# Edge sums of a graph network: the attention logit as a maximum of two sums accumulated by TensorE, and the rows signalled ahead of the copy of marks

### What is the reference?

```python
# layer 0 (edge list plus one loop per node)
e = jax.nn.leaky_relu(a_src[src] + a_dst[dst], NEG_SLOPE)      # slope 0.2
emax = jax.ops.segment_max(e, dst, num_segments=N)
ex = jnp.exp(e - emax[dst])
denom = jax.ops.segment_sum(ex, dst, num_segments=N)
alpha = ex / denom[dst]
agg = jax.ops.segment_sum(alpha[:, None] * xp[src], dst, num_segments=N)
...
# layer 1, eight heads
e = jax.nn.leaky_relu(a1[src] + a2[dst], negative_slope=ALPHA)  # slope 0.2
m = jax.ops.segment_max(e, dst, num_segments=n)
ex = jnp.exp(e - m[dst])
s = jax.ops.segment_sum(ex, dst, num_segments=n)
alpha = ex / s[dst]
msg = ft[src] * alpha[:, :, None]
out = jax.ops.segment_sum(msg, dst, num_segments=n)
```

### Which lines change?

ScalarE signals `ready` before the copy of marks and not after it. The two values that a node contributes are replaced, once per layer, by `reach - top` and `0.2 * reach - top`. TensorE adds the three bf16 pieces itself: three matmuls with 2H columns accumulate where one with 6H columns stood, so 12 per step instead of 4. VectorE reads the two sums from PSUM, adds the source's part to each, and after marking takes the maximum. The clamp at zero leaves VectorE's chain: the weight is clamped at 1 within the weighing instruction, and in the denominators of layer 1 ScalarE computes `exp(-relu(-z))` in two instructions.

```diff
@@ -611,7 +611,6 @@
         oneT = sb("_oneT", [P, 2, BLOCK], BF16)
         parts = sb("_parts", [P, NT, 3 * 2 * H], BF16)
         stage = sb("_stage", [P, 4, 3 * 2 * H], BF16)
-        near = sb("_near", [128, 2, BW, 2 * H])
         if H == 1:
             won = sb("_won", [128, 2, BW, P])
         else:
@@ -619,13 +618,14 @@
         ident = sb("_ident", [128, 128], BF16)
         flat = msg[:, :, :, :].rearrange("p a w x -> p (a w x)") if H > 1 else None
         early = (won if H == 1 else msg)[0:P, :, :, :].rearrange("p a w x -> p (a w x)")
-        rest = early[:, 0:NT * 2 * H].rearrange("p (t x) -> p t x", t=NT)
+        rest, whole = [early[:, i * NT * 2 * H:(i + 1) * NT * 2 * H].rearrange("p (t x) -> p t x", t=NT) for i in range(2)]
         z = sb("_z", [128, 2, BW, H])
         y = sb("_y", [128, 2, BW, H])
+        below = sb("_below", [128, 2, BW, H])
         gathered = [sem(f"_gathered{r}") for r in range(R)]
-        landed, freed, split, split_chain, marked, turned, kept, scored, zchain, zed, exped, weighed, summed, added = [
-            sem(n) for n in ("_landed", "_freed", "_split", "_split_chain", "_marked", "_turned", "_kept", "_scored", "_zchain", "_zed",
-                             "_exped", "_weighed", "_summed", "_added")]
+        landed, freed, split, split_chain, marked, turned, kept, scored, branched, zed, exped, bounded, weighed, summed, added = [
+            sem(n) for n in ("_landed", "_freed", "_split", "_split_chain", "_marked", "_turned", "_kept", "_scored", "_branched", "_zed",
+                             "_exped", "_bounded", "_weighed", "_summed", "_added")]
         ends_set, laid, ready = sem("_ends_set"), sem("_laid"), sem("_ready")
         side = side_of(c)
         if H == 1:
@@ -638,7 +638,7 @@
         turn_bank, sum_banks = m.bank[0], m.bank[2:4]
         ends = m.bank[6][:, 0:NBLK * BW]
         wts = m.bank[6][:, NBLK * BW:NBLK * BW + 2 * BW * H].rearrange("p (s w h) -> p s w h", s=2, w=BW)
-        scores_of = [m.bank[1][:, i * BW * 6 * H:(i + 1) * BW * 6 * H].rearrange("p (w x) -> p w x", w=BW) for i in (0, 1)]
+        scores_of = [m.bank[1][:, i * BW * 2 * H:(i + 1) * BW * 2 * H].rearrange("p (w x) -> p w x", w=BW) for i in (0, 1)]
 
         def valid(p):
             return 0 <= p < STEPS
@@ -706,10 +706,11 @@
                 def scores(p):
                     pe.wait_ge(kept, p + 1)
                     if p >= 1:
-                        pe.wait_ge(zchain, 4 * p - 3)
+                        pe.wait_ge(branched, 2 * p)
                     for w in range(BW):
-                        ins = pe.matmul(scores_of[p % 2][:, w, :], oneT[:, p % 2, w * 128:(w + 1) * 128],
-                                        stage[:, p % 4, :], start=True, stop=True)
+                        for c in range(3):
+                            ins = pe.matmul(scores_of[p % 2][:, w, :], oneT[:, p % 2, w * 128:(w + 1) * 128],
+                                            stage[:, p % 4, c * 2 * H:(c + 1) * 2 * H], start=(c == 0), stop=(c == 2))
                     ins.then_inc(scored, 1)
 
                 def turn(p):
@@ -751,9 +752,11 @@
                         if p >= 2:
                             a.wait_ge(weighed, p - 1)
                         a.activation(wts[:, p % 2, :, :], z[:, p % 2, :, :], ACT.Exp).then_inc(exped, 1)
+                        a.activation(below[:, p % 2, :, :], z[:, p % 2, :, :], ACT.Relu, scale=-1.0).then_inc(bounded, 1)
                         if p >= 2:
                             a.wait_ge(summed, p - 1)
-                        a.activation(msg[:, p % 2, :, D:D + H], z[:, p % 2, :, :], ACT.Exp).then_inc(laid, 1)
+                        a.wait_ge(bounded, p + 1)
+                        a.activation(msg[:, p % 2, :, D:D + H], below[:, p % 2, :, :], ACT.Exp, scale=-1.0).then_inc(laid, 1)
 
                 def keep(p):
                     tile = tile_of(p)
@@ -771,11 +774,11 @@
                     side.scalar(a, i)
                     if valid(i - 3):
                         expose(i - 3)
-                    if valid(i):
-                        keep(i)
                     if valid(i - 2):
                         a.wait_ge(landed, landed_of(i - 2))
                         a.sem_inc(ready, 1)
+                    if valid(i):
+                        keep(i)
 
             @block.vector
             def _(v):
@@ -786,12 +789,14 @@
                     k.link(v.tensor_tensor(self_z[:, :, :], m.acc[:, :, D:D + 1], m.adm[:, :, 0:1], ALU.add))
                     k.link(v.scalar_tensor_tensor(self_z[:, :, :], self_z[:, :, :], SLOPE, self_z[:, :, :], ALU.mult, ALU.max))
                     v.tensor_tensor(self_z[:, :, :], self_z[:, :, :], m.adm[:, :, 1:2], ALU.subtract).then_inc(self_zed, 1)
-                whole = m.adm[:, :, 0:2 * H]
+                reach, top = m.adm[:, :, 0:H], m.adm[:, :, H:2 * H]
                 piece = [parts[:, :, i * 2 * H:(i + 1) * 2 * H] for i in range(3)]
                 k = Chain(v, split_chain, 0)
                 k.link(v.tensor_copy(ident[:, :], m.ident[:, :]))
-                k.link(v.tensor_copy(piece[0], whole))
-                k.link(v.tensor_tensor(rest[:, :, :], whole, piece[0], ALU.subtract))
+                k.link(v.tensor_tensor(whole[:, :, 0:H], reach, top, ALU.subtract))
+                k.link(v.scalar_tensor_tensor(whole[:, :, H:2 * H], reach, SLOPE, top, ALU.mult, ALU.subtract))
+                k.link(v.tensor_copy(piece[0], whole[:, :, :]))
+                k.link(v.tensor_tensor(rest[:, :, :], whole[:, :, :], piece[0], ALU.subtract))
                 k.link(v.tensor_copy(piece[1], rest[:, :, :]))
                 k.link(v.tensor_tensor(rest[:, :, :], rest[:, :, :], piece[1], ALU.subtract))
                 v.tensor_copy(piece[2], rest[:, :, :]).then_inc(split, 1)
@@ -820,36 +825,30 @@
                     if H == 1:
                         if p >= 2:
                             v.wait_ge(summed, p - 1)
-                        v.tensor_tensor(won[:, p % 2, :, :], one[:, p % O, :, :], wts[:, p % 2, :, :].to_broadcast([128, BW, P]),
-                                        ALU.mult).then_inc(weighed, 1)
+                        v.scalar_tensor_tensor(won[:, p % 2, :, :], wts[:, p % 2, :, :].to_broadcast([128, BW, P]), 1.0,
+                                               one[:, p % O, :, :], ALU.min, ALU.mult).then_inc(weighed, 1)
                     else:
-                        v.tensor_tensor(msg[:, p % 2, :, 0:D].rearrange("p w (h x) -> p w h x", h=H),
-                                        rows_of(p, 0, D).rearrange("p w (h x) -> p w h x", h=H),
-                                        wts[:, p % 2, :, :].unsqueeze(3).to_broadcast([128, BW, H, D // H]),
-                                        ALU.mult).then_inc(weighed, 1)
+                        v.scalar_tensor_tensor(msg[:, p % 2, :, 0:D].rearrange("p w (h x) -> p w h x", h=H),
+                                               wts[:, p % 2, :, :].unsqueeze(3).to_broadcast([128, BW, H, D // H]), 1.0,
+                                               rows_of(p, 0, D).rearrange("p w (h x) -> p w h x", h=H),
+                                               ALU.min, ALU.mult).then_inc(weighed, 1)
 
                 for i in range(STEPS + 5):
                     p, p3, p5 = i, i - 3, i - 5
                     zq, yq = z[:, p3 % 2, :, :], y[:, p3 % 2, :, :]
                     if valid(p3):
+                        here = rows_of(p3, D, D + H)
+                        v.wait_ge(ready, p3 + 1)
                         v.wait_ge(scored, p3 + 1)
-                        v.tensor_reduce(near[:, p3 % 2, :, :], scores_of[p3 % 2].rearrange("p w (c x) -> p w x c", c=3),
-                                        AX.X, ALU.add).then_inc(zchain, 1)
+                        if H > 1 and p3 >= 2:
+                            v.wait_ge(laid, p3 - 1)
+                        v.tensor_tensor(zq, here, scores_of[p3 % 2][:, :, 0:H], ALU.add).then_inc(branched, 1)
+                        v.scalar_tensor_tensor(yq, here, SLOPE, scores_of[p3 % 2][:, :, H:2 * H], ALU.mult, ALU.add).then_inc(branched, 1)
                     if valid(p):
                         mark(p)
                     if valid(p3):
-                        here = rows_of(p3, D, D + H)
-                        v.wait_ge(ready, p3 + 1)
-                        v.wait_ge(zchain, 4 * p3 + 1)
-                        if H > 1 and p3 >= 2:
-                            v.wait_ge(laid, p3 - 1)
-                        v.tensor_tensor(zq, here, near[:, p3 % 2, :, 0:H], ALU.add).then_inc(zchain, 1)
-                        v.wait_ge(zchain, 4 * p3 + 2)
-                        v.scalar_tensor_tensor(yq, zq, SLOPE, zq, ALU.mult, ALU.max).then_inc(zchain, 1)
-                        v.wait_ge(zchain, 4 * p3 + 3)
-                        v.tensor_tensor(zq, yq, near[:, p3 % 2, :, H:2 * H], ALU.subtract).then_inc(zchain, 1)
-                        v.wait_ge(zchain, 4 * p3 + 4)
```

(3 more changed lines are left out.)

### What did one profiled run look like?

How to read it: one execution, slowest core, us unless ns; L and a number is a source line. 1 busy time by engine, 2 the same in 40 slices (tenths; PEclk the granted TensorE clock), 3 DMA queues, 4 the chain that set the end, 5 groups by cost and what they waited for, 6 DMA issues and landing times. The chain is left out here.

```text
span 1867.8 us, 33348 instructions
## 1 busy us (share of the span) xinstructions
PE 1521.4 (81%) x9468; PEld 1263.8 (68%) x9468; DVE 1155.1 (62%) x3311; ACT 657.8 (35%) x2160; POOL 1009.5 (54%) x1093
## 2 busy tenths in 40 slices
PE   4488888898898968999936886988888867899991
PEld 4355656687775657999923775766666646799991
DVE  7586767775686663221174887878888888521214
ACT  4432222234324553333324434543322326423230
POOL 4577775777771002555403777777777722255540
PEclk9698998899999989999967999999999995999995
DMA  7533333333331055666563344444343302677667
GB/s 143 146 106 106 106 103 83 106 107 108 106 107 29 1 187 175 211 214 215 167 158 98 109 110 109 109 110 110 108 110 110 108 16 85 215 209 216 208 191 216
DMA packets 148022, 244.17 MB, mean 131 GB/s; under 512 B 53398, under 2 KB 83397, under 8 KB 147587
## 3 DMA queue, kind: packets, MB, share of 16 engines
q0 software_dynamic: 48384, 134.19, 25.8%
q1 hardware_dynamic: 97335, 106.27, 19.5%
q10 hardware_dynamic: 2124, 1.54, 0.4%
HBM read 210.48 MB, written 31.21 MB: 129 GB/s over the span
## 5 line engine op out<-in xcount | busy, mean ns | idle before, releaser
L683 POOL DMA_INDIRECT es_rows<-table,eall x784 | 746.0, 952 | 336.8 <-issue 235.6
L703 PE MATMUL bank<-es_msg,es_one 128*125 128x264 f32 x976 | 254.9, 406 | 87.0 <-DVE es_msg L826 87.0
L703 PE MATMUL bank<-es_rows,es_won 128*125 x976 | 261.7, 414 | 70.2 <-DVE es_won L823 69.8
L766 ACT ACTIVATE es_oneT<-bank 125x512 bf16<-125x512 f32 x244 | 145.3, 596 | 372.7 <-PE bank L722 370.8
L703 PEld LDWEIGHTS bank<-es_msg,es_one 128*125 128x125 f32 x976 | 177.1, 191 | 123.3 <-DVE es_msg L826 95.8
L703 PEld LDWEIGHTS bank<-es_rows,es_won 128*125 128x125 f32 x976 | 185.0, 200 | 104.0 <-issue 76.7
L1407 DVE TENSOR_TENSOR xT<-bank,xT 128x256 f32<-128x256 f32 x112 | 47.6, 425 | 327.2 <-PE bank L1258 327.2
L1301 ACT ACTIVATE xT<-bank,ffn_b1s 128x128 f32<-128x128 f32 x448 | 128.1, 369 | 303.0 <-PE bank L1248 303.0
L1248 PE MATMUL bank<-ffn_xbT,ffn_w 128*128 128x128 f32 x1792 | 220.1, 276 | 0.0
L1258 PE MATMUL bank<-ffn_w,xT 128*128 x896 | 211.6, 379 | 0.0
L1248 PEld LDWEIGHTS bank<-ffn_xbT,ffn_w 128*128 128x128 f32 x1792 | 210.8, 193 | 0.1
(11 more groups left out here) (448 smaller groups left out, 2347.9 us busy)
## 6 DMA issues: line engine op xcount, KB each, us to landing
ffn_w<-in_L_ffn_W SPq DMA_DIRECT2D x112, 512.0 KB
es_rows<-table,eall POOLq DMA_INDIRECT x784
ffn_w<-yrows SPq DMA_DIRECT2D x16, 560.0 KB
ffn_w<-in_L_ffn_W SPq DMA_DIRECT2D x2, 4096.0 KB
xrows<-acc SPq DMA_DIRECT2D x10, 560.0 KB
table<-acc SPq DMA_DIRECT2D x5, 577.5 KB
table<-acc SPq DMA_DIRECT2D x5, 564.4 KB
xT<-yrows SPq DMA_DIRECT2D x4, 560.0 KB
```

The source lines that it names most:

```text
L683: pool.indirect_dma_start(rows[:, q % R, w, :], None, m.table[H], bass.IndirectOffsetOnAxis(ap=m.eall[:, at:at + 1], axis=0)).then_inc(gat ...
L703: ins = pe.matmul(sum_banks[p % 2][0:P, 0:W], left, right, start=(w == 0), stop=(w == BW - 1))
L766: a.activation(oneT[:, p % 2, :], turn_bank[0:P, :], ACT.Copy).then_inc(kept, 1)
```

### What were the times without the change?

| | |
|---|---|
| median of 3 runs | 1868.52 us (1864.76 to 1869.58) |
| the profiled execution: its time, its span | 1869.52 us, 1867.8 us |
| granted TensorE clock, mean over the span | 0.922 of full speed |
| TensorE matmuls / weight loads, busy | 1521.4 us (81%) / 1263.8 us (68%) |
| VectorE busy | 1155.1 us (62%) |
| ScalarE busy | 657.8 us (35%) |
| GpSimd busy | 1009.5 us (54%) |
| last gather of layer 0 / last sum of its edges added | about 571 us / 579.5 us |
| last gather of layer 1 / last sum of its edges added | about 1499 us / 1531.9 us |

### What was expected?

GpSimd's gathers were taken to bound most of both edge stages; TensorE's added loads would cost about 12 us in each layer, less some 8 us for stalls, turn wait and clock: 1884 us, 8 times in 10 between 1855 and 1906.

### Faster or slower?

Run time went down by 0.82%.

The changed kernel takes 1850.10 us (median of 5 runs, 1848.33 to 1853.93) against 1865.12 us for the kernel before in the same comparison (1863.63 to 1869.58): ratio 0.9918, 95% interval 0.9902 to 0.9934. It is 0.8% faster; the forecast was 1884 us and slower, with a range that began at 1855.

What follows compares the result with a forecast made beforehand.

Steps and rivals of the forecast that it cites:

- GpSimd sets the pace; only the full ring and the end of layer 1 can be won.: Both edge stages: gathers set the pace; winnable only layer 1's end (33 us against 8.5) and some 15 us of full ring.
- Much of the logits' wait is rows that have not landed, moving the signal doesn't bring those.: Logits' wait for ScalarE's signal: much of its 152 us is rows not landed, which moving the signal doesn't bring.
- some 8 us: Edge stages: deduction of some 8 us for stalls and the wait on the turn going away, and a clock above 0.94.
- Eight more weight loads are about 0.75 us per step.: TensorE, each step: four loads of turned marks take 0.38 us, so eight more cost about 0.75 us.
- TensorE becomes slower than the gathers, some 12 us in each layer.: Later half of each edge stage, with mixing work: TensorE at 62 to 66 of 60 us, costing about 12 us per layer.
- VectorE saves 0.5 us per step.: VectorE, from addition of pieces to the accumulator's addition: 1.72 us per step becomes 1.2, so 0.5 us saved.
- The strongest way to the other side.: Rival: added loads fit gaps, earlier signal and shorter chain win 20 us in layer 1, rest layer 0: 1845 us; faster 0.27.

### Why was the forecast wrong?

**The cause.** Giving the signal "rows have landed" ahead of ScalarE's copy of marks is enough for the whole gain. With that one move in the kernel before, the kernel took 1849.46 us against 1865.71, ratio 0.9912 (0.9899 to 0.9925); the whole change has 0.9918 (0.9902 to 0.9934). The late signal stood behind ScalarE's wait for TensorE's turn of marks, and that behind the mixing matmuls. So a step's logits began only after that turn, and the weighed marks came late for the sums. The kernel before, timeline of such a step in layer 0 with the gather that follows it:

```profile
302.28 0.39 PE L722 MATMUL bank<-es_ident,es_one 128*125 128x128 bf16 x4
...
302.89 0.16 DVE L846 TENSOR_TENSOR es_z<-es_rows,es_near 128x4 f32<-128x4 f32 x1 [2.29 <-ACTq L778]
...
304.01 0.69 DVE L1849 TENSOR_TENSOR mix_kv<-bank,w_bkv 125x512 f32<-125x512 f32 x1
...
305.81 0.67 DVE L823 TENSOR_TENSOR es_won<-es_one,bank 128x500 f32<-128x500 bf16 x1
...
306.62 3.23 PE L703 MATMUL bank<-es_rows,es_won 128*125 x8 [1.78 <-DVE es_won L823]
...
310.15 0.94 POOL L683 DMA_INDIRECT es_rows<-table,eall  x1 [5.50 <-SPq L672]
```

VectorE waits 2.29 us for the signal and begins the logit (L846) only behind the turn (L722). It then does its own share of the mixing work, from 304.01 on, and comes to the weighing (L823) at 305.81. TensorE idles 1.78 us for that, less than the 2.29 us that VectorE had lost, and the sums then take 3.23 us where 1.96 is usual. The granted clock from 306.60 to 309.80 is 0.60, so part of it runs at the lower of the two levels, 1.2 GHz. The slot comes free late, and the next gather waits 5.50 us for it. Three such waits between 280 and 340 us make 11.0 of the 12.3 us of full ring in layer 0. With the one move, TensorE's sums in the stretch from 60 to 600 us wait 46.0 us for the weighing instead of 69.8, and the ring is never full.

**"GpSimd sets the pace; only the full ring and the end of layer 1 can be won."** Right, and it fits every run. 391 spacings of 1.25 us between the 392 gathers of a layer make 489 us. The kernel before took 502.6 and 491.6 from first to last gather, the changed one 493.0 and 491.3; less the waits for a full ring, every layer of all seven traces has 489 to 494 us. After the change ScalarE waits 212.2 us for rows to land, so faster consumers have nothing more to win there. The window of gain had been named at some 15 us of full ring and part of 33 us at the end of layer 1; in the profiled pair the gathers of layer 0 take 9.6 us less and the end of layer 1 takes 4.3 us less.

**"Much of the logits' wait is rows that have not landed, moving the signal doesn't bring those."** True as a sentence: the wait is 178.8 us after the change, against 152.1 before. But it led to a price for the signal, part of "some 8 us" with stalls and clock, and that was half of the truth. The move alone gave 16 us. The sum of a wait mixes two things: rows that are late, and turns that are late. As we read the traces, only the second costs time, and only where the weighing then comes after TensorE wants it; how many steps are of that kind was not counted.

**"Eight more weight loads are about 0.75 us per step."** This is the step that turned the sign: it put 12 us on each layer, and without that term the forecast's own sum is some 8 us faster than before. The forecast took the 0.38 us that a row shows for four loads as their price and doubled it for eight. From the start of the first of four to the next instruction's load it is 0.30 us in the kernel before (1509.03 to 1509.33), and with twelve it is 0.51 us in the changed one (1494.38 to 1494.89): 0.21 us for eight more pairs, 0.026 each. With 36 pairs it is 1.10 us, 0.025 for each further one. The first of four loads stands beside the last matmul of the sums, so even the 0.30 us is mostly its wait: the second starts at 1509.25, 0.22 us behind it, and the other two and the next instruction's load follow 0.02 to 0.03 us apart. The kernel before, timeline:

```profile
1509.03 0.37 PEld L711 LDWEIGHTS bank<-es_stage,es_oneT 125*128 125x128 bf16 x4
...
1509.33 0.31 PEld L722 LDWEIGHTS bank<-es_ident,es_one 128*125 128x125 bf16 x4
```

The kernel after, timeline:

```profile
1494.38 0.58 PEld L712 LDWEIGHTS bank<-es_stage,es_oneT 125*128 125x128 bf16 x12
...
1494.89 0.32 PEld L723 LDWEIGHTS bank<-es_ident,es_one 128*125 128x125 bf16 x4
```

The Trainium skill, page "TensorE: Matmul & The Clock Gate", section "Back-to-back issue gap", gives an issue floor of about 25 ns for a matmul of 1 to 64 columns taken by itself. The traces agree with that figure, with 0.026 and 0.025 us, though here each matmul has a load in front of it. The section warns that with such loads this isolated figure counts too little at small widths; for these matmuls of 2 and 16 columns it did not.

**"TensorE becomes slower than the gathers, some 12 us in each layer."** It did not. Matmul busy time was read as capacity used: 54 of 60 us plus 12. (It also counted 16 steps in a stretch where the trace has 14.) But after the change a stretch with 59.19 of 60 us of matmuls still issues its 49 gathers. The mechanism is real further on: with 0.6 us more per step (the scores done three times) the ring was full for 10.4 and 16.7 us and the kernel took 1895.80 us. So the term was mis-sized, 0.75 for 0.21. In that slower kernel the same stretch shows less matmul time, 57.02 us, and only 43 gathers:

```profile
480.00:540.00 60.00, 57.02 (x732) 49.17 (x731) 31.18 (x97) 16.15 (x45) 40.43 (x43) 0.94 0.36 97
```

The Trainium skill, page "Perfetto Trace Analysis", section "Identifying the Most-Contended Engine", warns that matmul busy share is no good measure of a kernel's distance from its limit; these two stretches agree.

**"VectorE saves 0.5 us per step."** It saves more: from the first instruction after the scores to the addition it was 1.72 us, and is 0.89 (1495.28 to 1496.17). The kernel after, timeline:

```profile
1495.28 0.19 DVE L845 TENSOR_TENSOR es_z<-es_rows,bank 128x32 f32<-128x32 f32 x1 [0.25 <-PE bank L712]
...
1495.38 0.18 DVE L846 SCALAR_TENSOR_TENSOR es_y<-es_rows,bank 128x32 f32<-128x32 f32 x1
...
1496.17 0.42 DVE L814 TENSOR_TENSOR acc<-acc,bank 125x264 f32 x1
```

With the signal left late and the marking put first, the rest of the change was worth 12.7 us (1854.25 against 1866.95 us, ratio 0.9939, 0.9919 to 0.9959). That is the shorter chain less what the added matmuls cost; which part of the shortening brings it was not separated. But the change also moved the marking behind the wait for the signal; with the late signal and that order the kernel took 1881.07 us (ratio 1.0083), slower than before. With the early signal neither shows: both roads end at the pace of the gathers. Nor does adding the pieces on TensorE: with that sum put back on VectorE the kernel took 1848.09 us, 2 us less than the changed kernel, within the measurement.

**"The strongest way to the other side."** The forecast's own rival, 1845 us, named the right causes (the added loads fit in, the earlier signal and shorter chain win), but put 20 us in layer 1 and the rest in layer 0. Some 11 us were won in layer 0 and some 5 in layer 1, so its nearness to 1850.10 is in part luck.

What stays open: in layer 1 the wait for a full ring was only 2.3 us before, and its end still shortened, by 4 to 7 us with the signal early (the kernel with the tripled scores aside) and by 4 us with the signal late and the marking first. Shorter steps leave fewer behind at the last gather, but how much of it comes from the last stretch itself was not separated.

### What carries over to other kernels?

Follow a signal back through the queue that sends it: what an in-order engine waits for just ahead of the signal becomes part of the signal. Put it, and any work that feeds another engine, ahead of waits that it doesn't need. When two edits shorten the same loop, expect the larger one and not their sum: here 16 us and 13 us make 15, because the gathers' pace lies beneath. And price an added instruction by the distance between starts when there are many, not by the length of a short group divided by its count.

### What did the hardware show that was not expected?

- Twelve loads of 128 columns each with a matmul of 2 or 16 columns behind it pass in 0.50 to 0.51 us, and 36 in 1.10 us, although a single load is recorded with 0.096 us (the median of both kernels).
- Short instructions of VectorE that don't depend on each other start 0.10 us apart (1495.28 and 1495.38), while those of the old chain, each waiting for the one before, started 0.22 to 0.23 us apart (1508.08, 1508.30, 1508.52, 1508.75), at nearly the same length of 0.18 to 0.19 us. The old chain, the kernel before:

```profile
1508.08 0.18 DVE L846 TENSOR_TENSOR es_z<-es_rows,es_near 128x32 f32<-128x32 f32 x1
1508.30 0.19 DVE L848 SCALAR_TENSOR_TENSOR es_y<-es_z 128x32 f32<-128x32 f32 x1
```

- After 3.77 us without work TensorE's sums took 3.80 us instead of 1.96. The kernel before, its timeline and the granted clock (0.50, the lower level, 1.2 GHz) of the stretch:

```profile
492.52 3.80 PE L703 MATMUL bank<-es_rows,es_won 128*125 x8 [3.77 <-DVE es_won L823]
```

```profile
492.50:496.00 3.50, 3.48 (x8) 2.64 (x9) 2.67 (x9) 0.31 (x2) 2.62 (x3) 0.50 0.46 118
```

So a late weighing costs twice: the idle time, and then the slow sums. This wait is not one that the early signal removes: ScalarE had the mixing work's Gelu to do (L1820, two instructions in 2.56 us, with a table load of 1.28 us on either side) before it came to the step's exponential (L749). With the signal alone moved, the longest wait of the sums for the weighing is still 5.1 us.
